# z W1 in halves of 256 columns, W2's low part in products of 256 columns, long rows of W2 with spacers, and a reordered last group

## The edit

z W1 is computed in two halves of 256 columns of the same PSUM bank, one after the other, so each group has 48 products of 256 columns for it in place of 24 of 512. The low part of W2 loses its two zero columns, and its products write 256 columns; those of the high part keep 258. The rows of the high part of W2 are 384 elements apart in place of 258, those of the low part 256. Five unused tiles (spacers) move the tiles behind them. For the last group z goes to banks 2 and 3, which frees it from the wait for the copies of u; the normalisation of group 13 comes behind the first hidden block on ScalarE; half of that group's statistics, u by halves, and the last `base_rows` come in another order on VectorE, as do the powers on GpSimd; the transposes of q stand elsewhere; the last output is stored in three pieces from two engines in place of two from one.

```diff
+    W2ROW = D + P
-        w2_hi, w2_lo = sb("w2_hi", [P, HC, W2N], F32R), sb("w2_lo", [P, HC, W2N], F32R)
+        w2_hi, w2_lo = sb("w2_hi", [P, HC, W2ROW], F32R), sb("w2_lo", [P, HC, D], F32R)
+        sb("spacer_x", [P, 16])
...
+        sb("spacer_z", [P, 72])
         zt_hi, zt_lo = sb("zt_hi", [P, DC, GN], F32R), sb("zt_lo", [P, DC, GN], F32R)
+        sb("spacer_h", [P, 32])
...
+        sb("spacer_u", [P, 24])
...
+        ps_last_zt = ps[:, 2:4, :]
...
-            def split_product(o, w, m, first, last):
+            def split_product(o, w, m, first, last, low=None):
                 for j, (a, b) in enumerate(((1, 0), (0, 1), (0, 0))):
-                    mm = nc.tensor.matmul(o, w[a], m[b], start=first and j == 0, stop=last and j == 2)
+                    mm = nc.tensor.matmul(o if low is None or b == 0 else low, w[a], m[b], start=first and j == 0,
+                                          stop=last and j == 2)
...
-                    for c in range(DC):
-                        if hc == 0:
-                            pe.wait_ge(s["zt_lo_ready"], g.n * DC + c + 1)
-                        mm = split_product(ps[:, W1_BANK[hc], :],
-                                           (w1_hi[:, c, hc * P:(hc + 1) * P], w1_lo[:, c, hc * P:(hc + 1) * P]),
-                                           (zt_hi[:, c, :], zt_lo[:, c, :]), c == 0, c == DC - 1)
+                    for cols in (slice(0, GN // 2), slice(GN // 2, GN)):
+                        for c in range(DC):
+                            if hc == 0:
+                                pe.wait_ge(s["zt_lo_ready"], g.n * DC + c + 1)
+                            mm = split_product(ps[:, W1_BANK[hc], cols],
+                                               (w1_hi[:, c, hc * P:(hc + 1) * P], w1_lo[:, c, hc * P:(hc + 1) * P]),
+                                               (zt_hi[:, c, cols], zt_lo[:, c, cols]), c == 0, c == DC - 1)
...
-                                       (w2_hi[:, hc, :], w2_lo[:, hc, :]), hc == 0, hc == HC - 1)
+                                       (w2_hi[:, hc, 0:W2N], w2_lo[:, hc, :]), hc == 0, hc == HC - 1,
+                                       ps[:, W2_BANK[k], 0:D])
...
             # TensorE, last group
-            z_product(end)
+            z_product(end, ps_last_zt)
...
             # ScalarE, last group
-            zt_high(end)
-            final_norm(Group(0, NG - 3))
+            zt_high(end, ps_last_zt)
             for hc in range(HC):
                 hidden(end, hc)
                 if hc % 2:
                     squares(end, hc // 2)
+                if hc == 0:
+                    final_norm(Group(0, NG - 3))
...
             # VectorE, last group
-            hidden_stats(Group(0, NG - 2))
+            for ks in HALVES:
+                u_rows(Group(0, NG - 2), ks)
+            zt_low(end, ps_last_zt)
+            final_stats(Group(0, NG - 3), HALVES[1])
+            final_aggregate(Group(0, NG - 3))
             final_bias(Group(0, NG - 3))
-            u_rows(Group(0, NG - 2))
-            zt_low(end)
             base_rows(Group(0, NG - 2))
             final_sum(Group(0, NG - 2), ALL, ps_v, Group(0, NG - 4))
             hidden_low(end, 0)
             hidden_low(end, 1)
+            base_rows(end)
             final_stats(Group(0, NG - 2))
...
             square_sums(end, ps_last_q)
-            base_rows(end)
             final_bias(Group(0, NG - 2))
```

More of the change, by code:

```diff
@@ L227, in store, with store_one @@
                     stored[g.par], 16)
-            def store_half(g, ks, sem, count):
+            def store_one(g, k, sem, count):
                 sp.wait_ge(sem, count)
-                sp.dma_start(out[g.n, :, ks[0]:ks[-1] + 1, :], y[:, g.par, ks[0]:ks[-1] + 1]).then_inc(
-                    stored[g.par], 16)
+                sp.dma_start(out[g.n, :, k:k + 1, :], y[:, g.par, k:k + 1]).then_inc(stored[g.par], 16)
             first = Group(0, 0)
@@ L260, in _ @@
             store(Group(0, NG - 2))
-            store_half(Group(0, NG - 1), HALVES[0], s["y_ready"], (NG - 1) * GR + 2)
-            store_half(Group(0, NG - 1), HALVES[1], s["y2_ready"], 2)
+            store_one(Group(0, NG - 1), 2, s["y2_ready"], 1)
+            store_one(Group(0, NG - 1), 3, s["y2_ready"], 2)
             sp.wait_ge(stored[0], 16 * (NG // 2))
-            sp.wait_ge(stored[1], 16 * (NG // 2 + len(HALVES) - 1))
+            sp.wait_ge(stored[1], 16 * (NG // 2 + 2))
         @block.tensor
         def _(pe):
-            def split_product(o, w, m, first, last):
+            def split_product(o, w, m, first, last, low=None):
                 for j, (a, b) in enumerate(((1, 0), (0, 1), (0, 0))):
-                    mm = nc.tensor.matmul(o, w[a], m[b], start=first and j == 0, stop=last and j == 2)
+                    mm = nc.tensor.matmul(o if low is None or b == 0 else low, w[a], m[b], start=first and j == 0,
+                                          stop=last and j == 2)
                 return mm
@@ L351, in v_product, with z_product @@
                         mm.then_inc(s["v_done"], 2)
-            def z_product(g):
+            def z_product(g, o=ps_zt):
                 pe.wait_ge(s["gp_ready"], g.n + 1)
-                wait(pe, s["u0_ready"], g.n * GR)
+                if g.n < NG - 1:
+                    wait(pe, s["u0_ready"], g.n * GR)
                 for k in range(GR):
@@ L359, in z_product @@
                     for c in range(DC):
-                        mm = nc.tensor.matmul(ps_zt[:, c, k * N:(k + 1) * N], x1[:, g.par, k, c * P:(c + 1) * P],
+                        mm = nc.tensor.matmul(o[:, c, k * N:(k + 1) * N], x1[:, g.par, k, c * P:(c + 1) * P],
                                               gp[:, g.par, k, :], start=True, stop=True)
@@ L401, in w2_last @@
                 for hc in range(HC):
-                    if hc == HC - 1:
-                        pe.wait_ge(s["h_ready"], g.n * HC + HC)
-                        q_transposes(g, ps_last_q)
                     pe.wait_ge(s["h_lo_ready"], g.n * HC + hc + 1)
                     for k in range(GR):
+                        if hc == HC - 1 and k == 2:
+                            pe.wait_ge(s["h_ready"], g.n * HC + HC)
+                            q_transposes(g, ps_last_q)
                         mm = split_product(ps[:, LAST_BANK[k], 0:W2N],
                                            (h_hi[:, hc, k * N:(k + 1) * N], h_lo[:, hc, k * N:(k + 1) * N]),
-                                           (w2_hi[:, hc, :], w2_lo[:, hc, :]), hc == 0, hc == HC - 1)
+                                           (w2_hi[:, hc, 0:W2N], w2_lo[:, hc, :]), hc == 0, hc == HC - 1,
+                                           ps[:, LAST_BANK[k], 0:D])
                         if hc == HC - 1:
@@ L459, in step @@
                     w2_product(g, k)
-                q_transposes(g, ps_q)
+                if not early:
+                    q_transposes(g, ps_q)
                 w2_product(g, 3)
+                if early:
+                    q_transposes(g, ps_q)
             first = Group(0, 0)
@@ L503, in t_copy, with zt_high @@
                 nc.scalar.copy(tt[:], ps_t).then_inc(s["tt_ready"], 1)
-            def zt_high(g):
+            def zt_high(g, zt=ps_zt):
                 act.wait_ge(s["z_done"], g.n + 1)
                 for c in range(DC):
-                    nc.scalar.copy(zt_hi[:, c, :], ps_zt[:, c, :]).then_inc(s["zt_hi_ready"], 1)
+                    nc.scalar.copy(zt_hi[:, c, :], zt[:, c, :]).then_inc(s["zt_hi_ready"], 1)
             def hidden(g, hc):
@@ L537, in softmax_exp, with x1_apply @@
                                      accum_out=e_sum[:]).then_inc(s["e_ready"], 1)
-            def x1_apply(n):
+            def x1_apply(n, ks=ALL):
                 act.wait_ge(s["nmr1_ready"], n.n + 1)
                 wait(act, s["base_ready"], n.n - 1)
-                for k in range(GR):
+                for k in ks:
                     nc.scalar.activation(x1[:, n.par, k, :], r1[:, k, :], ACT.Identity, bias=nmr1[:, k:k + 1],
@@ L634, in _ @@
             final_norm(end, HALVES[0], ps_end)
+            act.wait_ge(s["y_ready"], (NG - 1) * GR + 2)
+            act.dma_start(out[end.n, :, 0:2, :], y[:, end.par, 0:2]).then_inc(stored[end.par], 16)
         @block.vector
@@ L731, in w2_low, with zt_low @@
                 dve.wait_ge(s["w2_hi_ready"], 1)
-                V.tensor_tensor(w2_lo[:, :, 0:D], w2_c[:], w2_hi[:, :, 0:D].bitcast(F32),
+                V.tensor_tensor(w2_lo[:], w2_c[:], w2_hi[:, :, 0:D].bitcast(F32),
                                 ALU.subtract).then_inc(s["w2_lo_ready"], 1)
-            def zt_low(g):
+            def zt_low(g, zt=ps_zt):
                 for c in range(DC):
                     dve.wait_ge(s["zt_hi_ready"], g.n * DC + c + 1)
-                    V.tensor_tensor(zt_lo[:, c, :], ps_zt[:, c, :], zt_hi[:, c, :].bitcast(F32),
+                    V.tensor_tensor(zt_lo[:, c, :], zt[:, c, :], zt_hi[:, c, :].bitcast(F32),
```

(35 more changed lines are left out.)

## The computation

```python
w = mask * einsum('bid,bid->bi', q, adj @ (k * mask)) / 16        # q, k = split(x @ Wqk)
x = _layernorm(x + softmax(w, axis=1)[:, :, None] * (x @ Wv))
# hypergraph_conv(x, adj, W, b) = Dn * (H @ (Be * (H^T @ (x @ W^T)))) + b,  H = (adj != 0)
h = relu(hypergraph_conv(x, adj, W1, b1))                         # W1: (512, 256)
h = layer_norm(h, gamma, beta)
y = hypergraph_conv(h, adj, W2, b2)                               # W2: (256, 512)
return _layernorm(x + (y + x))
```

## Baseline

| | before |
|---|---|
| time, median of 3 runs | 407.97 us (407.88 to 408.19) |
| profiled execution, its own time | 408.4 us |
| its span in the profile | 406.6 us |
| granted TensorE clock, mean | 0.998 |
| PE busy | 394.6 us (97%), 2696 matmuls |
| PEld busy (weight loads) | 357.6 us (88%), 2696 loads |
| DVE busy | 336.5 us (83%) |
| ACT busy | 283.5 us (70%) |
| POOL busy | 218.0 us (54%) |

### Its profile

One profiled execution on the slowest core, in us unless ns is written; L12 is line 12 of the kernel. 1 busy time (PEld: TensorE's weight loads), 2 busy tenths in 40 slices (PEclk: granted clock), 3 DMA queues, 4 the chain that ended last, 5 costly groups with the idle time before them and its releaser, 6 DMA issues. The chain is left out here.

```text
span 406.6 us, 8038 instructions
## 1 busy us (share of the span) xinstructions
PE 394.6 (97%) x2696; PEld 357.6 (88%) x2696; DVE 336.5 (83%) x1098; ACT 283.5 (70%) x499; POOL 218.0 (54%) x200
## 2 busy tenths in 40 slices
PE   7999999999999999999999999999999999999893
PEld 6889989999898999989899998989999898999681
DVE  3477898897979889798988979798897979887875
ACT  3549575868859586885958678595868859584672
POOL 1835456565555656555565655556565555644122
PEclk9999999999999999999999999999999999999999
DMA  8821407140441615044161513416160441411102
GB/s 258 307 74 42 167 3 207 54 171 37 96 165 54 206 54 184 24 110 151 54 206 55 164 44 93 168 54 206 54 183 25 97 164 54 155 54 27 52 1 104
DMA packets 19489, 44.50 MB, mean 109 GB/s; under 512 B 4340, under 2 KB 4468, under 8 KB 19444
## 3 DMA queue, kind: packets, MB, share of 16 engines
q1 hardware_dynamic: 19016, 43.20, 32.4%
q10 hardware_dynamic: 432, 0.79, 0.5%
HBM read 35.56 MB, written 8.42 MB: 108 GB/s over the span
## 5 line engine op out<-in xcount | busy, mean ns | idle before, releaser
L271 PE MATMUL ps<-w_hi,h_lo 128*128 128x258 f32 x256 | 74.0, 289 | 0.0
L271 PE MATMUL ps<-w_hi,h_hi 128*128 128x258 f32 x256 | 73.0, 285 | 0.0
L271 PE MATMUL ps<-w_lo,h_hi 128*128 128x258 f32 x256 | 72.3, 282 | 0.0
L999 POOL TENSOR_TENSOR q<-sq 128x512 f32<-128x512 f32 x31 | 43.2, 1395 | 41.2 <-ACT sq L520 41.2
L271 PE MATMUL ps<-zt_hi,w_lo 128*128 128x512 f32 x128 | 53.6, 419 | 0.0
L513 ACT ACTIVATE h<-ps,vec_cols 128x512 f32<-128x512 f32 x64 | 43.8, 685 | 13.1 <-PE ps L271 11.4
L988 POOL TENSOR_TENSOR u_lo<-u,u_hi 128x512 fp32r<-128x512 f32 x28 | 36.2, 1291 | 29.4 <-ACT u_hi L527 24.9
L271 PE MATMUL ps<-zt_hi,w_hi 128*128 128x512 f32 x128 | 50.7, 396 | 0.0
L271 PE MATMUL ps<-zt_lo,w_hi 128*128 128x512 f32 x128 | 50.5, 395 | 0.0
L543 ACT ACTIVATE x<-r,nmr,rstd 128x256 f32<-128x256 f32 x64 | 33.3, 591 | 23.2 <-DVE nmr L722 23.2
L271 PEld LDWEIGHTS ps<-w_lo,h_hi 128*128 128x128 f32 x256 | 48.8, 191 | 0.0
(11 more groups left out here) (132 smaller groups left out, 1110.9 us busy)
## 6 DMA issues: line engine op xcount, KB each, us to landing
xt_in<-in_xt SPq DMA_DIRECT2D x16, 512.0 KB, 7.5
x_in<-in_x SPq DMA_DIRECT2D x16, 512.0 KB, 7.1
out_x<-y SPq DMA_DIRECT2D x15, 512.0 KB, 2.6
at_in<-in_adj_t SPq DMA_DIRECT2D x16, 256.0 KB, 5.2
a_in<-in_adj SPq DMA_DIRECT2D x16, 256.0 KB, 5.4
mask_in<-in_nodemask SPq DMA_DIRECT2D x16, 256.0 KB, 6.0
dn_rows<-dn_dram SPq DMA_DIRECT2D x16, 256.0 KB, 4.7
f<-in_w_t SPq DMA_DIRECT2D x2, 512.0 KB, 9.1
```

What stands on the lines that cost most here:

```text
L271: mm = nc.tensor.matmul(o, w[a], m[b], start=first and j == 0, stop=last and j == 2)
L999: Q.tensor_tensor(q1[:, half, :], sq[:, 2 * half, :], sq[:, 2 * half + 1, :], ALU.add).then_inc(s["q1_ready"], 1)
```

## Expected

TensorE was taken to set the time in the steady steps, by the pace of its products. Gains of 1.5 + 1.8 + 1.6 + 0.8 = 5.7 us gave 402.3 us, between 399.8 and 405.3.

## Measured

Change in run time: +0.66%.

| | before | after |
|---|---|---|
| time, median of 7 runs | 408.13 us (407.87 to 408.44) | 411.01 us (409.61 to 411.92) |
| ratio, 95% interval | 1 | 1.0066 [1.0053, 1.0079] |
| profiled execution, its own time | 408.4 us | 411.01 us |
| its span | 406.6 us | 409.2 us |
| PE busy | 394.6 us | 395.5 us |

The kernel became 2.9 us slower. The runs after lie 2.3 us apart, those of before 0.6 us.

What follows compares the result with a forecast made beforehand.

Steps and rivals of the forecast that it cites:

- More loads alone should cost nothing: TensorE's steady steps: all products compared already load weights of their own, so extra weight loads were claimed to cost 0.
- z W1 gains 1.5 us: z W1 halves at 0.1138 us each, 6.4 ns less per pair than one 512-column product; 2.5 us at most, 1.5 taken.
- The forecast pace of 0.1138: Distance in us between 256-column v products, expected for the z W1 halves and the low part of W2.
- The low part of W2 gives 1.8 us: h W2, low part: 256 products drop from 0.1208 to 0.1138 us each, a gain of 1.8 us.
- the 7 ns: h W2 products: extra time of 258 columns (0.1208 us) over 256 (0.1138), put down to row distance or the two columns.
- The high part gives up to 3.4 us, taken as 1.6: h W2, high part, 512 products: up to 3.4 us if row distance causes the 7 ns, otherwise nothing; 1.6 taken.
- The tail gives a net 0.8 us: Last group: shorter wait and chain, against the moved 2.08 us normalisation and more VectorE work; net gain estimated at 0.8 us.
- The pieces named as gains: Last group: z waits less than the 1.49 us, and 1.2 us of base leave the chain before the last statistics.
- The way to slower, about 411 us: Halves at 0.1208 cost 2.9 us, row distance gives nothing, moved normalisation delays last group 2 us; chance of slower 0.03.

## Afterwards

### Why the prediction was wrong

It said 402.3 us, a gain of 5.7, and the kernel lost 2.9 (408.1 to 411.0 us).

The main cause is two waits of TensorE that the change created: one for f (the sum that the last normalisation takes) in the last group, and one for the second low part of z in the first hidden block of every step. Without both of them the changed kernel took 407.2 us, 3.8 less than the 411.0 and 0.9 less than before. How the 3.8 us are shared out depends on the order. With only the wait for f taken away it took 409.6, 1.4 less, and putting the first block back into products of 512 columns gave the other 2.4. With only the first block put back it took 410.5, 0.5 less (in its trace the wait for f was 2.9 us and the clock stayed low for longer), and taking away the wait for f gave the other 3.3.

- **"More loads alone should cost nothing", and z W1 gains 1.5 us.** This is the step that failed most: the halves alone, on the kernel before, cost 2.3 us (410.4). The 384 more loads did cost nothing that shows: the halves of the last two blocks ran at 0.1177 us, 0.2355 for two against 0.2340 for one product of 512 columns, and the last three blocks of a step with what lies between them went from 5.250 to 5.191 us. What was not looked at is the order. All products of one half now precede the other half, so the fourth product needs the second low part of z after three short products. Before the change it had 0.30 us to spare, after it 0.05; the first block grew from 1.484 to 1.641 us. That is 0.157 x 16 = 2.5 us. The prediction took the pace from a place where nothing is waited for, and never read when the operands of the first block were ready. Halves in an order that asks for the second low part last were not run. That it is the order, and not the width of the products in that block, is therefore read from the rows, and from the other three blocks: they wait for no part of z, and grew by no more than 0.02 us with halves. The forecast pace of 0.1138 was not out of reach either: with the first block whole, the halves of the last two ran at 0.1136 us in 9 of 14 steps. Even there the last three blocks gained only about 0.05 us a step against the 5.250 us.
- **The low part of W2 gives 1.8 us.** No gain shows in its own distance, from its start to the next: 0.120 us before and 0.119 to 0.121 after (means over ten steps, in the traces of all kernels with these products), though it now writes 256 columns. Read like this, the two columns are not what the 7 ns are paid for; they were not taken away alone.
- **The high part gives up to 3.4 us, taken as 1.6.** (512 products at 7 ns are 3.6.) Its distance fell from 0.122 to between 0.118 and 0.119 us. Both parts together save 0.096 us a step, 1.5 in all by the trace, against 1.8 + 1.6; W2's part of the change with the rows and spacers, tried alone, saved 0.8 us (407.3). Rows and spacers were not tried apart.
- **The tail gives a net 0.8 us.** It lost 1.5 us on top of the products, and 2.6 with the products of before (410.6). The pieces named as gains were there: z of the last group started 23.65 us after the last step did (25.34 before), and the last rows of y were ready 8.9 us after the transposes of q began (10.5 before, though the transposes now begin six products later). What was missed is one row of VectorE's order: f of group 14 is now made behind the statistics of group 13 and a wait of 1.25 us for GpSimd, and the third hidden block of TensorE waits for f. This cost 2.71 us, and then TensorE ran at 1.2 GHz for its next 14 products, 0.213 us apart in place of 0.115, another 1.4 us in that trace (14 x 0.098). With idle time filled by unused products the clock held, but the median fell by only 0.5 us, within the intervals. Without the wait for f the kernel took 409.6 us, as long as with the whole last group of before (409.5), so the rest of the reordering gave nothing of the 0.8. Nor were the stores priced: in three pieces they end 0.4 us later after the last rows of y than in two.
- **The way to slower, about 411 us.** The number was met, its reasons only in part, so that is luck. The halves did not run at 0.1208, and W2's part as a whole did give something. The moved normalisation delays the hidden blocks by two waits of 0.7 us once f is out of the way. The last group is then as long as before (53.3 us against 53.1) although z starts 1.7 us earlier, so these waits may well cost what was won; the normalisation was not moved back alone.

Left open: why the first steps start up to 0.6 us later in some traces (21.46 to 22.21 us over all kernels, 21.61 before), which is the likeliest home of the 1.0 us that the kernel with a whole first block and halves in the other three still lost (409.3) though its steps are within 0.03 us of those before; and why the same z W1 products take 0.1136 us in some steps and 0.1177 in others.

### What to carry to other kernels

Splitting a product, or changing the order of its parts, changes when each operand is needed: read when the last operand of the first products is written, and keep the order that asks for the late one last. A stall of 0.15 us among pipelined matmuls hardly shows in lists of waits, only in the distances of starts, and sixteen of them come to 2.5 us. Before work is put ahead of another piece on an engine that looks idle, ask who waits for that piece, and whether that wait still guards anything there: the wait for f in the last group guarded no bank, and taking it away gave 1.4 us. In a stretch without overlap such a wait can also cost the clock, as in three traces here.

### What the runs showed of the hardware

- The granted clock stood at 1.00, TensorE started no product from 384.99 to 387.98 us, and the next 2 us ran at 0.50 (1.2 GHz); it was back at 1.00 from 392 us on. In another trace the clock stood at 0.50 from 386 to 392 us after a wait of 2.9 us, so nearly the same wait was followed by stretches of different length. The changed kernel's seven times run from 409.61 to 411.92 us; the mean clock of the two shortest is 0.995 and 0.996, that of the four longest 0.991 to 0.994. The Trainium skill, page "TensorE: Matmul & The Clock Gate", section "What's actually happening", describes this as a gate that halves the clock by default and that activity opens; the traces agree with both levels.
- The same page of the Trainium skill, section "Back-to-back issue gap", states N / 2.4 + 2.5 ns between isolated matmuls of N columns; by that, as an estimate, two halves are 218.3 ns and one whole product 215.8. The trace of the changed kernel has 235.5 for two halves, that of the kernel before 234.0 for a whole one, and each product here loads weights of its own: the levels differ, and the measurement decides. Where the halves ran at 113.6 ns, two were 227.2, less than the whole one, which the estimate does not give.
- Of products with 256 columns and a weight load each, those of v take 0.1138 us. Those of z W1 take 0.1177 in the steady steps of the changed kernel, and 0.1136 in its last group (11 distances in 1.25 us), where the other engines are nearly idle. With the first hidden block whole they take 0.1136 in 9 of 14 steady steps too. So neither the addresses nor idle neighbours alone set that pace; what does was not tried.
- The first fp32r product after a run of plain fp32 ones takes 0.20 to 0.22 us to the next with 256 columns, and 0.31 to 0.34 us with 512.
